# Edge attention on a graph: three stages over edge tiles replaced by one pass over blocks of nodes

## The diff under test

`score_edges`, `join_tops`, `attend` and `output` give way to `run_attention`, which goes over the 98 half blocks of nodes once. For each half block SyncE loads the block's own rows and three windows of 128 relation rows, and GpSimd gathers three windows of source rows. TensorE turns the own rows (4 transposes) and the source rows (3), and multiplies the source rows by the weights and the score vector (3 matmuls of 129 columns). VectorE takes the dst part of the scores as a dot product of each own row with one vector; TensorE turns those columns, broadcast, into rows (4 transposes), and VectorE picks the value of each edge with a mask. In batches of 4 blocks the scores are turned to one row for each window, where scans on VectorE give the maximum, the sum and the share of each edge. Twelve half blocks later a mask weighed by the shares adds up the edge rows (3 matmuls of 172 columns), and the dst part is added for whole nodes (4 transposes and 4 matmuls). Nothing of `c` or `agg` goes to DRAM.

The relation rows with their scores are laid out for each edge in DRAM ahead of time by GpSimd: 196 gathers of 128 rows of 132 values, 77 of them during the degree counting and 119 during the normalisation of the input, 7 to a store. In the degree counting one of four one-hot masks moves from VectorE to ScalarE, as a Sign of steps. The scatter target is no longer zeroed in this branch. The bodies of `run_attention` that are not shown load x and the own rows, store the result, copy turned tiles from PSUM (ScalarE) and turn, exponentiate and divide the scores.

```diff
+        REL_GROUPS, REL_EARLY = TILES // HS, 11
+        def relation_rows(pool, lo, hi):
+            rings = [t[:, :, :].rearrange("p e f -> p (e f)")[:, 0:HS * REL].rearrange("p (k f) -> p k f", k=HS)
+                     for t in (row_ids, same)]
+            got_, put_ = added[0], added[1]
+            for n in range(lo, hi):
+                ring = rings[n % 2]
+                if n >= 2:
+                    pool.wait_ge(put_.sem, put_.base + 16 * (n - 1))
+                    own_instruction(pool)
+                for k in range(HS):
+                    t = n * HS + k
+                    pool.indirect_dma_start(out=ring[:, k, :], out_offset=None, in_=rel_table,
+                                            in_offset=bass.IndirectOffsetOnAxis(ap=type_idx[:, t:t + 1], axis=0))\
+                        .then_inc(got_.sem, 16)
+                pool.wait_ge(got_.sem, got_.base + 16 * HS * (n + 1))
+                pool.dma_start(rel_edges[n * HS * P:(n + 1) * HS * P, :].rearrange("(k p) f -> p k f", k=HS), ring)\
+                    .then_inc(put_.sem, 16)
+            if hi == REL_GROUPS:
+                pool.dma_start(rel_edges[TILES * P:(TILES + 1) * P, :], ring[:, 0, :]).then_inc(put_.sem, 16)
+                pool.wait_ge(put_.sem, put_.base + 16 * (REL_GROUPS + 1))
...
-                sp.wait_ge(s_set.sem, 4)
-                for a, n in zero_parts(agg, NP):
-                    sp.dma_start(a, zeros[:, 0:n]).then_inc(zeroed.sem, 16)
...
+                pool.wait_ge(inverse_in.sem, 1)
+                pool.dma_start(rel_table.rearrange("(c p) f -> p c f", c=2), rel_x).then_inc(added[2].sem, 16)
+                pool.wait_ge(added[2].sem, added[2].base + 16)
+                relation_rows(pool, 0, REL_EARLY)
...
+                with act.Fori(0, TILES // HS) as r:
+                    for k in range(HS):
+                        t = r * HS + k
+                        act.wait_ge(counted.sem, counted.after(t - HS))
+                        nc.scalar.activation(oh_c[:, k, 1, :], iota_c[:, :], ACT.Sign, bias=step_at[:, bass.ds(t, 1)])\
+                            .then_inc(root_in.sem, 1)
...
-                            last = v.tensor_scalar(oh_c[:, k, w, :], iota_c[:, :],
-                                                   node_at[:, 2 * w + 1, bass.ds(t, 1)], None, ALU.is_equal)
-                        last.then_inc(onehot.sem, 1)
+                        v.tensor_scalar(oh_c[:, k, 0, :], iota_c[:, :], node_at[:, 1, bass.ds(t, 1)], None,
+                                        ALU.is_equal).then_inc(onehot.sem, 1)
...
+                    def load_rel(n):
+                        c_kept.wait(sp, 2 * (n - 3) + 1)
+                        for h in range(2):
+                            q = 2 * n + h
+                            for j in range(WIN):
+                                first = sp.value_load(rel_first[q:q + 1, j:j + 1], min_val=0, max_val=TILES * P)
+                                sp.dma_start(rel_in[n % 3][:, h * WIN + j, :], rel_edges[bass.ds(first, P), :])\
+                                    .then_inc(rel_got.of(q), 16)
...
+                    def turn_own(q):
+                        n, h = q // 2, q % 2
+                        if h == 0:
+                            own.wait(pe, n)
+                        own_flat.wait(pe, q - 1)
+                        for g in range(HG):
+                            last = nc.tensor.transpose(banks[0][:, g * P:g * P + P], in_b[:, n % DS, h * HG + g, :], ident[:, :])
+                        last.then_inc(own_turned.of(q), 1)
+                    def turn_src(q):
+                        n, h = q // 2, q % 2
+                        got.wait(pe, q)
+                        src_flat.wait(pe, q - 1)
+                        for j in range(WIN):
+                            last = nc.tensor.transpose(banks[1][:, j * P:j * P + P], got_rows[:, n % DS, h * WIN + j, :],
+                                                       ident[:, :])
+                        last.then_inc(src_turned.of(q), 1)
+                    def edge_products(q):
+                        src_flat.wait(pe, q)
+                        c_kept.wait(pe, q - 1)
+                        for j in range(WIN):
+                            last = nc.tensor.matmul(banks[2][:, j * (P + 1):(j + 1) * (P + 1)],
+                                                    turned_src[q % 2][:, j * P:j * P + P], src_w, start=True, stop=True)
+                        last.then_inc(c_made.of(q), 1)
+                    def dst_scores(q):
+                        node_scored.wait(pe, q)
+                        v_used.wait(pe, q - 1)
+                        for g in range(HG):
+                            last = nc.tensor.transpose(banks[3][:, g * P:g * P + P],
+                                                       node_score[q % 2][:, g:g + 1].to_broadcast([P, P]), ident[:, :])
+                        last.then_inc(v_made.of(q), 1)
+                    def aggregate(r):
+                        mask.wait(pe, r)
+                        agg_flat.wait(pe, r - 1)
+                        by_g = banks[4][:, :].rearrange("p (g q) -> p g q", g=HG)
+                        for j in range(WIN):
+                            p0 = FIRST_P[j]
+                            last = nc.tensor.matmul(by_g[:, :, p0:p0 + WP], edges_of(r)[:, j, 0:P],
+                                                    weighed_mask[r % 3][:, j, :].rearrange("p (g q) -> p g q", g=HG),
+                                                    start=j == 0, stop=j == WIN - 1, skip_group_check=True)
+                        last.then_inc(agg_made.of(r), 1)
+                    def node_rows(r):
+                        n, h = r // 2, r % 2
+                        agg_flat.wait(pe, r)
+                        out_left.wait(pe, r - 1)
+                        for g in range(HG):
+                            to = banks[5][:, g * P:g * P + P]
+                            nc.tensor.matmul(to, turned_sum[r % 2][:, g * P:g * P + P], ident[:, :], start=g == 0, stop=False,
+                                             is_transpose=True, skip_group_check=True)
+                            last = nc.tensor.matmul(to, turned_own[n % KEEP][:, h * HALF + g * P:h * HALF + g * P + P],
+                                                    weights[:, W_RD, :], start=False, stop=g == HG - 1, skip_group_check=True)
+                        last.then_inc(out_made.of(r), 1)
...
+                    for q in range(halves_n + late_by):
+                        r = q - late_by
+                        if q < halves_n:
+                            turn_own(q)
+                            turn_src(q)
+                        if 0 <= r < halves_n:
+                            aggregate(r)
+                        if q < halves_n:
+                            edge_products(q)
+                            dst_scores(q)
+                        if 0 <= r < halves_n:
+                            node_rows(r)
+                        if q - 1 in batch_of_end:
+                            turn_scores(batch_of_end[q - 1])
+                        if q - 3 in batch_of_end:
+                            turn_shares(batch_of_end[q - 3])
...
+                    def node_scores(q):
+                        n, h = q // 2, q % 2
+                        own.wait(dve, n)
+                        v_made.wait(dve, q - 2)
+                        node_scored.wait(dve, q - 1)
+                        for g in range(HG):
+                            last = v.tensor_tensor_reduce(out=spare[g], in0=in_b[:, n % DS, h * HG + g, :], in1=dst_row, scale=1.0,
+                                                          scalar=0.0, op0=ALU.mult, op1=ALU.add,
+                                                          accum_out=node_score[q % 2][:, g:g + 1])
+                        last.then_inc(node_scored.of(q), 1)
+                    def keep_edges(q):
+                        n = q // 2
+                        h = q % 2
+                        c_made.wait(dve, q)
+                        rel_got.wait(dve, q)
+                        agg_made.wait(dve, 2 * (n - KEEP) + h)
+                        v.tensor_tensor(edges_of(q)[:, :, 0:P + 1], banks[2][:, 0:WIN * (P + 1)].rearrange("p (w f) -> p w f", w=WIN),
+                                        rel_in[n % 3][:, h * WIN:(h + 1) * WIN, 0:P + 1], ALU.add).then_inc(c_kept.of(q), 1)
+                    def dst_parts(q):
+                        z, at = columns(q)
+                        v_made.wait(dve, q)
+                        by_g = banks[3][:, :].rearrange("p (g q) -> p g q", g=HG)
+                        for j in range(WIN):
+                            w, p0 = q * WIN + j, FIRST_P[j]
+                            last = v.scalar_tensor_tensor(out=junk[j].rearrange("p (g q) -> p g q", g=HG),
+                                                          in0=span_w[:, 0, :].rearrange("p (g q) -> p g q", g=HG),
```

(125 more changed lines are left out.)

217 lines of the change are left out of this document (211 added, 6 removed).

## The program it belongs to

```
h = relu(layernorm(x))                            # 50000 x 128
triple = concat([h[src], h[dst], relation_embedding[edge_type]])   # 25000 x 384
c = triple @ W1 + b1                              # 25000 x 128
b = leaky_relu(c @ w2, 0.01)                      # one score for each edge
ex = exp(b - segment_max(b, dst)[dst])
alpha = ex / segment_sum(ex, dst)[dst]
agg = segment_sum(c * alpha[:, None], dst)        # 50000 x 128
x = x + leaky_relu(agg, 0.01)
```

## The kernel as it stood

| what | value |
|---|---|
| time, median of 3 runs (range) | 4457.22 us (4455.28 to 4458.55) |
| the profiled execution: its time, its span | 4454.77 us, 4453.0 us |
| busy share of the span: PE, DVE, ACT, POOL | 68%, 61%, 39%, 65% |
| degree counting, slices with steady work | about 48 to 194 us |
| normalisation of the input, writing the node table | about 245 to 420 us |
| last store of the node table of layer 2, first work of the attention (timeline) | 3490.84 us, 3494.36 us |
| break between `score_edges` and `attend` | about 4,000 us |
| zeros written to DRAM in the first 100 us, in scatter targets of `attend` | 25.7 MB at up to 430 GB/s |

### Profiler output for the unedited kernel

The page is one execution under the profiler, slowest core; times in us unless marked ns, Lnnn a source line. Parts: engine busy times, 40 slices in busy tenths (PEclk is TensorE's granted clock), DMA queues, the critical chain, the costliest instruction groups (busy, mean ns, idle before and its releaser), DMA issues. The chain is left out here.

```text
span 4453.0 us, 80048 instructions
## 1 busy us (share of the span) xinstructions
PE 3009.0 (68%) x19061; PEld 2546.0 (57%) x19061; DVE 2735.4 (61%) x11248; ACT 1717.8 (39%) x4413; POOL 2878.1 (65%) x2726
## 2 busy tenths in 40 slices
PE   4500777777766776667688878887898566656553
PEld 1100666566656766666577767776777455555443
DVE  7976888789993444343323323223777677768787
ACT  0077334335553545454433323332666422222221
POOL 2000777477757777777577767776777577765454
PEclk9855999988987888787799999998999899995555
DMA  6077444478883455554445545455889555547788
GB/s 252 12 237 255 145 146 152 149 225 276 276 264 108 149 161 155 153 159 150 125 150 160 165 131 159 156 160 164 286 281 287 159 130 131 131 105 226 245 256 289
DMA packets 545378, 814.82 MB, mean 183 GB/s; under 512 B 87313, under 2 KB 218545, under 8 KB 543506
## 3 DMA queue, kind: packets, MB, share of 16 engines
q1 hardware_dynamic: 375858, 567.83, 39.3%
q0 software_dynamic: 85920, 127.53, 11.9%
q10 hardware_dynamic: 83264, 115.64, 7.1%
HBM read 523.54 MB, written 334.80 MB: 193 GB/s over the span
## 5 line engine op out<-in xcount | busy, mean ns | idle before, releaser
L1928 POOL DMA_INDIRECT t_in_a<-table_a,idx_w x882 | 952.3, 1080 | 481.9 <-issue 273.3
L1928 POOL DMA_INDIRECT t_in_a<-table_b,idx_w x882 | 959.7, 1088 | 367.5 <-issue 361.4
L1953 PE MATMUL wide<-t_in_c,t_in_a 128*128 128x172 f32 x2940 | 557.5, 328 | 319.3 <-DMA t_in_a<-table_b,idx_w 251.9
L2061 ACT ACTIVATE feat<-wide 128x512 f32<-128x512 f32 x490 | 290.6, 593 | 1021.5 <-PE wide L1953 1020.7
L1953 PEld LDWEIGHTS wide<-t_in_c,t_in_a 128*128 128x128 f32 x2940 | 456.1, 198 | 355.8 <-DMA t_in_a<-table_b,idx_w 282.0
L2219 DVE TENSOR_TENSOR t_node_y<-wide,bias 128x512 f32<-128x512 f32 x294 | 200.9, 684 | 676.6 <-PE wide L2028 676.4
L2028 PEld LDWEIGHTS wide<-weights,feat 128*128 128x128 f32 x3920 | 525.0, 199 | 156.6 <-issue 148.7
L2028 PE MATMUL wide<-weights,feat 128*128 128x128 f32 x3920 | 536.4, 282 | 5.4 <-DVE t_node_y L2225 3.3
L2097 ACT ACTIVATE t_node_h<-t_node_y,scale 128x128 f32<-128x128 f32 x1176 | 468.4, 485 | 168.3 <-DVE scale L2270 166.7
L2238 DVE TENSOR_TENSOR t_node_y<-t_node_y,t_in_x 128x1024 f32<-128x1024 f32 x98 | 120.2, 1226 | 480.2 <-ACT t_node_y L2077 478.1
L2147 DVE TENSOR_TENSOR t_in_c<-span_w,loc_w 128x1032 f32<-128x1032 f32 x294 | 359.9, 1225 | 54.4 <-PE wide L1953 54.4
(11 more groups left out here) (298 smaller groups left out, 6292.5 us busy)
## 6 DMA issues: line engine op xcount, KB each, us to landing
t_in_b<-table_a SPq DMA_DIRECT2D x147, 512.0 KB, 5.5
t_in_b<-table_b SPq DMA_DIRECT2D x147, 512.0 KB, 5.6
xs<-t_node_y SPq DMA_DIRECT2D x147, 512.0 KB
t_in_x<-xs SPq DMA_DIRECT2D x147, 512.0 KB
table_b<-t_node_h ACTq DMA_DIRECT2D x98, 512.0 KB
table_a<-t_node_h ACTq DMA_DIRECT2D x98, 512.0 KB
t_in_x<-in_x SPq DMA_DIRECT2D x194, 256.0 KB
table_a<-t_node_h SPq DMA_DIRECT2D x49, 512.0 KB
```

Of the source, the lines that this page charges most:

```text
L1928: pool.indirect_dma_start(out=got_rows[:, n % DS, h * WIN + j, :], out_offset=None, in_=st.table, in_offset=bass.IndirectOffsetOnAxis(ap=i ...
L1953: last = nc.tensor.matmul(by_g[:, :, p0:p0 + WP], got_rows[:, k, h * WIN + j, :], window[:, n % MR, h * WIN + j, :].rearrange("p (g q) -> ...
L2061: nc.scalar.activation(flat_half(q), sum_bank(q)[:, :], ACT.Copy).then_inc(flat.of(q), 1)
```

## Measured

The edit saved 7.6% of the run time.

The kernel takes 4121.84 us (median of 4 runs, 4114.67 to 4123.07) against 4457.89 us before. The ratio is 0.9241, with a 95% interval of 0.9225 to 0.9257, a gain of 336 us; 4145 us was predicted, in a range of 4060 to 4260.

What follows compares the result with a forecast made beforehand. VectorE was taken to bound the new pass at 650 us; 4457 - 310 (pass) - 40 (counting) + 35 (normalisation) = 4142 us, taken as 4145 us, with a range of 4060 to 4260.

Steps and rivals of the forecast that it cites:

- The forecast of the direction: Whole kernel: faster by over 0.2%, chance 0.96, with one pass in place of the old attention, a gain of 310 us.
- The length of the pass: New attention pass: 650 us with waits, filling and draining, against about 962 us for the last layer before.
- the work of the 98 half blocks: New pass, VectorE: 540 us for 98 half blocks and some 50 us for 13 batches of scans.
- the 60 us for waits, filling and draining: New pass: allowance, including twelve half blocks of draining, within the 650 us taken.
- VectorE's half block: New pass: 5.5 us from seven accumulator instructions at about 0.38 us, three masks at 0.33, and 1.8 us of wide work.
- VectorE bounds the pass: New pass: VectorE sets the time at 5.5 us a half block, above TensorE's 4.8 us; GpSimd's gathers stay below.
- TensorE's term: New pass: 31 records a half block, 4.8 us, 475 us in all, busy enough to keep the full clock.
- The counting: Degree counting at the start: one mask of four on ScalarE takes 196 tiles from 0.78 to some 0.57 us, gaining 40 us.
- The normalisation: Input normalisation: 119 gathers and stores add 16 MB, about 50 us of traffic; with GpSimd's rounds, about 35 us lost.
- The rounds: GpSimd beside the input normalisation: 17 rounds of some 12 us, over 200 us in a stage of 175.
- The feared rival: New pass: SyncE's 294 window-start reads at 3.3 us pace it at 970 us, kernel 4,460 us; slower had chance 0.03.

## Looking back

### Why the prediction was right, and which of its terms were not

**The main cause of the gain is the attention in one pass.** From its first gather to the end the attention took 957.5 us before and 554.4 us after. With the old attention put back behind the new preparation, and with it the zeroing of its scatter target, the kernel took 4528.97 us, 407 us more than the changed kernel. The forecast of the direction rested on this and held. What went is the second half. The old scores alone, paced by 392 gathers that start 1.25 us apart, took 491.5 us, from 3495.46 us to the end of this gather:

```profile
3986.00 1.00 POOL L1463 DMA_INDIRECT norm<-table_a,slot_h  x1 [0.30 <-issue]
```

That is as long as the 98 half blocks of the new pass take from the first to the last, 494.4 us. Behind them came another 466 us, in which the edge rows were read back, weighed and added up tile by tile, while TensorE waited for a chain on VectorE at a granted clock of 0.50 (1.2 GHz), and the sums went to DRAM and back. The new pass has 60 us of filling and draining in their place. It keeps TensorE busy 187 of 220 us, at a granted clock of 1.00 (2.4 GHz). No run parts the shares of the gathers, the DRAM traffic and the clock in the gain.

**The length of the pass was put too high, 650 us for 554 us.** The mis-sized term is the work of the 98 half blocks, 590 us with the scans against 494 us measured; the 60 us for waits, filling and draining met the 60 us that lie ahead of the first and behind the last. VectorE's half block had been put at 5.5 us from the durations of lone instructions. When the leaving out of four matmuls freed it from TensorE, it took 4.4 us. Dot products of 128 columns that follow one another start 0.21 us apart, where 0.38 was counted (0.295 and 0.082 of a lone one), and picks of 172 columns 0.31 us apart; the wide adds and the masks were about right.

**"VectorE bounds the pass" was wrong for most half blocks, and right for those with scans.** With one VectorE instruction of 0.67 us left out of each half block, the pass fell by 22 us, where 45 to 60 us would follow if VectorE bounded it; with four matmuls left out of each it fell by 28 us. Plain half blocks took 4.80 us with or without that VectorE instruction, so TensorE and its waits set them; the two of eight that carry the scans of a batch took about 6.6 us, and there VectorE sets the time.

**TensorE's term, 4.8 us from 31 records, met the measured step by luck.** A half block has 35 records and not 31: eleven transposes of own rows, source rows and scores, six records of the three edge products, six of the three sums, and twelve of the output rows (four transposes and four matmuls). And TensorE was busy 0.127 us for a record (186.91 us for 1,477), where 0.156 was taken from another stage. That makes 4.4 us of work; the rest of the 4.80 us is a wait of 0.42 us for ScalarE to copy the turned source rows, which the forecast didn't have. It took TensorE for the engine with slack, and in plain half blocks the slack was VectorE's.

**The choice named in the change is not where the gain is.** With the dst part of the scores by one matmul of 512 columns, in place of VectorE's dot products and broadcast transposes, the kernel took 4115.27 us against 4121.84 us, with intervals that overlap. VectorE lost 38 us of work in 220 and TensorE gained 14. The half blocks with scans got shorter, 5.7 us, and the plain ones longer, 5.23 us with TensorE setting them, so that eight took 42.3 us against 41.9.

**The counting gained some 10 us and not 40.** A mask of four was moved to ScalarE, and VectorE's share was counted alone. The first row statistics of the normalisation behind it, before and then after:

```profile
244.77 1.65 DVE L1197 BATCH_NORM_STATS2 stats<-t_in_x 128x6 f32<-128x128 f32 x8 [4.57 <-DMA t_in_x<-in_x]
```

```profile
235.24 1.65 DVE L1249 BATCH_NORM_STATS2 stats<-t_in_x 128x6 f32<-128x128 f32 x8 [4.59 <-DMA t_in_x<-in_x]
```

ScalarE now sets the loop, by the groups between 48 and 190 us:

```profile
L602 ACT ACTIVATE t_in_b<-iota_c,top 128x392 bf16<-128x392 f16 x194 | 102.4, 608 | 0.3
L673 DVE TENSOR_SCALAR t_in_a<-iota_p,node_at 128x128 bf16<-128x128 f16 x382 | 84.8, 274 | 18.0 <-PE wide L586 17.3
...
L602 ACT ACT_TABLE_LOAD x27 | 34.6, 1283 | 0.5
```

A mask costs 0.53 us (102.4 over 194) and each turn of the loop, seven masks, loads a table first for 1.28 us: 0.71 us a tile, against 0.78 before. That is 14 us for 196 tiles, and the loop starts about 4 us later than before, at 45.2 us, behind the work on the relation table. The Trainium skill gives the load the same length, about 1283 ns (ScalarE: Activation LUTs, "What ACT_TABLE_LOAD costs"). It adds a drain of about 1380 ns for a switch to a different set. In this trace the load that starts at 100.29 us is followed by the next mask at 101.59, so no such time shows in the loop.

**The normalisation gave back 66 us and not 35.** From the first row statistics to the first gather of layer 0 it took 186.7 us before and 252.7 us after. The direction and both mechanisms were forecast, GpSimd's serial rounds and the added bytes. The rounds were sized at 12 us each and took about 15 beside the normalisation, because the wait for the last gather was up to 5.8 us while DMA was busy at 0.95, and 11.6 us once the normalisation was over:

```profile
338.94 0.94 POOL L273 DMA_INDIRECT row_ids<-rel_table,top  x1 [0.31 <-issue]
345.69 0.98 POOL L277 DMA_DIRECT2D rel_edges<-row_ids  x1 [5.80 <-DMA row_ids<-rel_table,top]
...
456.49 0.94 POOL L273 DMA_INDIRECT row_ids<-rel_table,top  x1 [0.30 <-issue]
459.24 0.98 POOL L277 DMA_DIRECT2D rel_edges<-row_ids  x1 [1.81 <-DMA row_ids<-rel_table,top]
```

The stage also waited behind the last normalised block (443.6 us) for the rounds still to come (the last store at 474.3), which the forecast took as overlapped in part. With the 119 gathers of this stage left out and their stores kept, layer 0 began 52 us earlier and the kernel took 4062.30 us. Of the 66 us the gathers and their rounds are thus 52 (20 by a slower normalisation, 32 by rounds that ran on behind it); with the stores alone the stage still took 200.0 us, 13 more than before. The Trainium skill puts the fixed cost of a DMA issued by GpSimd at about 2.0 us, most of it the wait for the written data to be confirmed (DMA: Bandwidth & Descriptors, "Anatomy of one DMA — SWDGE (gpsimd) path"); the wait of 1.81 us once the normalisation was over agrees with it. Beside the normalisation the same wait came to 5.80 us.

**The total came close because the misses cancel.** The pass was 96 us better than its term, and the preparation and the layers between were 77 us worse than theirs (+72 us against the -5 that -40 and +35 make). The feared rival, reads of window starts by SyncE at 3.3 us each, did not come: the six such loads of a block mostly take 5.8 to 6.3 us on SyncE, about 1 us each, where a block lasts 10.5 us.

**Open:** layers 0 to 2, whose code is the same, took 3064.0 us before and 3072 to 3079 us in every kernel with the new preparation. These 8 to 15 us weren't forecast, and no run isolates them; the kernels with the same code up to there differ by 7 us among themselves. Whether the rounds of gathers would overlap with a third buffer is open too: with two, issuing the next round before the wait left the time as it was, 4124.92 us, since 65 us of waits for gathers became 76 us of waits for stores.

### What to carry to other kernels

Count an engine's work in a row by the distance between starts in a timeline, not by the duration of one instruction; dot products of 128 columns with an accumulator cost VectorE 0.21 us here, and not 0.38. Where two engines come out close to each other, as 5.5 and 4.8 us did here, ask for each kind of step which of the two sets it: here TensorE set the plain half blocks and VectorE those with scans, and a trade of work between them was worth nothing that could be seen. Work put beside an "idle" stage has to be followed to the end of that stage: rounds that wait for their own DMA ran 31 us past it here, and gathers beside it slowed it by another 20. And look in the trace for table loads when a function runs in a loop on ScalarE: here one came in every turn.

### What the runs showed of the hardware that was not expected

- The table load of ScalarE came in every turn of a loop that uses one function alone: 27 loads of 1283 ns in the stretch from 48 to 190 us, in which no other activation function ran until the loop was over.
- VectorE's masks of 128 columns in 16-bit types had a mean of 246 ns in the counting before and 274 ns after, those of 392 columns 313 and 338 ns, with GpSimd issuing gathers beside them. Nothing was run to separate this from the other differences of that stage.
- Four dot products with accumulator reads take 0.21 us each, and the read of the accumulator, 75 ns, starts together with the next dot product.
- GpSimd starts the gathers of a round 1.25 us apart, 0.95 busy and 0.30 between, whether DMA is busy (338.94 us) or not (456.49 us); only the wait for the landing changed.
